# Reading VectorE's target-block register ahead of the messages in the second sweep of a graph network

**Trace summary.** One profiled execution on the slowest core, in us unless ns is written; L12 is line 12 of the kernel. 1 busy time (PEld: TensorE's weight loads), 2 busy tenths in 40 slices (PEclk: granted clock), 3 DMA queues, 4 the chain that ended last, 5 costly groups with the idle time before them and its releaser, 6 DMA issues. The chain is left out here.

```text
span 1156.2 us, 22920 instructions
## 1 busy us (share of the span) xinstructions
PE 910.6 (79%) x5587; PEld 629.2 (54%) x5588; DVE 834.0 (72%) x2121; ACT 510.4 (44%) x1484; POOL 729.7 (63%) x768
## 2 busy tenths in 40 slices
PE   2326546289999995882899999999999999999973
PEld 2223222045555553782676777777777767777653
DVE  8451011067777877861799999999999999999977
ACT  2213121022322222652566666666666666666630
POOL 5777777577777771001677777677767777776710
PEclk9857667689999998886899999999999999999996
DMA  9401011178777773014555554555555555555402
GB/s 335 108 15 34 24 33 43 40 231 242 242 238 241 239 233 63 32 65 162 181 164 176 181 166 160 177 174 166 165 177 175 163 173 175 169 161 178 143 2 91
DMA packets 107467, 171.56 MB, mean 148 GB/s; under 512 B 36038, under 2 KB 79162, under 8 KB 107292
## 3 DMA queue, kind: packets, MB, share of 16 engines
q0 software_dynamic: 31584, 122.92, 33.9%
q1 hardware_dynamic: 72060, 46.71, 13.3%
q10 hardware_dynamic: 3776, 1.38, 0.6%
HBM read 151.61 MB, written 19.35 MB: 148 GB/s over the span
## 5 line engine op out<-in xcount | busy, mean ns | idle before, releaser
L1118 POOL DMA_INDIRECT ring<-tab_d,ed x166 | 160.6, 968 | 69.1 <-issue 31.6
L765 PE MATMUL ps<-ring,aw 128*128 128x512 f32 x332 | 184.4, 643 | 22.6 <-DVE aw L713 14.4
L682 POOL DMA_INDIRECT ring<-xt_d,ed x166 | 158.4, 954 | 58.3 <-issue 43.6
L1128 POOL TENSOR_TENSOR dot<-ring,ed 128x768 f32<-128x768 f32 x83 | 122.2, 1473 | 110.8 <-issue 90.0
L424 POOL DMA_INDIRECT slots_d<-stage,stage_pos x157 | 154.4, 983 | 57.9 <-issue 48.7
L1160 PE MATMUL ps<-oh,mm_sb 128*128 128x128 f32 x1328 | 184.1, 282 | 4.9 <-DVE acc L1301 4.9
L1160 PEld LDWEIGHTS ps<-oh,mm_sb 128*128 128x128 f32 x1328 | 161.0, 192 | 23.3 <-issue 17.7
L1222 ACT ACTIVATE ohs<-oh,ed 128x128 f32<-128x128 f32 x498 | 161.5, 388 | 0.0
L1253 ACT ACTIVATE S_sb<-ps 128x512 f32<-128x512 f32 x166 | 90.1, 595 | 115.2 <-PE ps L1209 115.2
L1162 PE MATMUL ps<-ohs,mm_sb 128*128 128x384 f32 x332 | 134.7, 488 | 0.0
L1276 DVE TENSOR_TENSOR ps<-S_sb,ps 128x1024 f32<-128x1024 f32 x83 | 102.0, 1229 | 17.9 <-ACT S_sb L1253 16.4
(11 more groups left out here) (215 smaller groups left out, 1765.9 us busy)
## 6 DMA issues: line engine op xcount, KB each, us to landing
ilb<-f_d SPq DMA_DIRECT2D x83, 128.0 KB
ed<-slots_d SPq DMA_DIRECT2D x166, 38.0 KB, 3.5
tab_d<-tabrow SPq DMA_DIRECT2D x5, 896.0 KB, 3.7
f_d<-ft SPq DMA_DIRECT2D x83, 38.0 KB
slots_d<-fill SPq DMA_DIRECT2D x7, 418.0 KB, 4.4
ring<-xt_d,ed POOLq DMA_INDIRECT x166, 4.0
hcat<-f_d SPq DMA_DIRECT2D x83, 32.0 KB
s0b<-f_d SPq DMA_DIRECT2D x83, 32.0 KB
```

Of the source, the lines that this page charges most:

```text
L682: gp.indirect_dma_start(xg[:, c, k, :], None, xt_d[:, :], bass.IndirectOffsetOnAxis(ap=ed[:, c, k, JD:JD + 1].bitcast(I32), axis=0))\
L765: pe.matmul(ps[:, 2 * u, :], aw[:, r, k, :], xg[:, c, k, 0:D], start=(alone or k == 0), stop=(alone or k == 1))
L1118: gp.indirect_dma_start(xj[:, r, k, :], None, tab_d[:, :], bass.IndirectOffsetOnAxis(ap=ed[:, c, k, JD:JD + 1].bitcast(I32), axis=0))\
L1128: gp.tensor_tensor(dot[:, u, :, :, :], xj[:, r, :, P:D].rearrange("p k (m n) -> p k m n", m=3), ed[:, c, :, IL + 2:IL + 5].unsqueeze(3).to ...
```

**Old kernel.**

- median of three runs: 1157.99 us
- span of the profiled execution: 1156.2 us
- VectorE (DVE) busy: 834.0 us, 72% of the span
- TensorE (PE) busy: 910.6 us, 79%
- ScalarE (ACT) busy: 510.4 us, 44%
- GpSimd (POOL) busy: 729.7 us, 63%
- accumulation in `acc`, L1301: 88 times, 60.5 us busy, 24.9 us idle before it, of that 16.3 us "issue"
- product of the factors, L1276: 83 times, 102.0 us busy, 17.9 us idle before it, of that 16.4 us for ScalarE's copy L1253

**Task.**

```python
w = ssp(edge_attr @ W_f1) @ W_f2 * (ssp(s0 @ W_s1) @ W_s2)
w1, w2, w3, w4 = jnp.split(w, 4, axis=-1)
x0e, x1e = split_irreps(x[edge_src])
sh0, sh1 = (edge_sh[:, 0], edge_sh[:, 1:4])
out0 = w1 * x0e * sh0[:, None] + w4 * (jnp.einsum('eum,em->eu', x1e, sh1) / jnp.sqrt(3.0))
out1 = w2[:, :, None] * x0e[:, :, None] * sh1[:, None, :] + w3[:, :, None] * x1e * sh0[:, None, None]
edge_feat = merge_irreps(out0, out1)
out = jax.ops.segment_sum(edge_feat, edge_dst, num_segments=old_x.shape[0])
```

**Modification.** A new step `target`, four groups behind like `accumulate`, reads the block's register and keeps it; `accumulate` uses the kept register. The step stands behind `accumulate_first` and ahead of `messages`; `accumulate_first` does nothing outside the last five groups. `value_load`, which `blocks` calls, reads an entry of a table in SBUF into a register of the engine.

```diff
--- before.py
+++ after.py
@@ -1300,8 +1300,14 @@
                     dst_ = acc[:, bass.ds(blk_r, 1), 0:D].rearrange("p b n -> p (b n)")
                     v.tensor_tensor(dst_, dst_, psA, ALU.add).then_inc(acc2_done, 1)
 
+                held = {}
+
+                def target(g, c, n):
+
+                    held[0] = blocks(v, g)[-1]
+
                 def accumulate(g, c, n):
-                    add_sums(g, 1 if mixed(g) else 0, blocks(v, g)[-1])
+                    add_sums(g, 1 if mixed(g) else 0, held[0])
 
                 def accumulate_first(g, c, n):
 
@@ -1331,7 +1337,7 @@
                     v.wait_ge(ed2[c], n * 64)
                     after(v, hid_ready, g - 1)
                     v.tensor_scalar(ohT[:, u, :], ilb[:, c, :], pcol[:, 0:1], None, ALU.is_equal).then_inc(ohT_ready, 1)
-                pipelined(v, (2, scaled_features), (3, one_hot), (3, weights), (4, accumulate_first), (3, messages), (2, softplus), (0, turned_one_hot), (4, accumulate),
+                pipelined(v, (2, scaled_features), (3, one_hot), (3, weights), (4, accumulate_first), (4, target), (3, messages), (2, softplus), (0, turned_one_hot), (4, accumulate),
                           (1, products), ring=U)
 
 
```

**Outcome.** Change in run time: -0.69%.

The changed kernel took 1148.97 us (median of 6 runs, 1145.81 to 1151.86) against 1157.53 us of the kernel before, timed beside it (6 runs, 1156.28 to 1160.33): a ratio of 0.9931 with a 95% interval of 0.9906 to 0.9956, 8.6 us less. The profiled execution has a span of 1146.3 us, against 1156.2 us before.

What follows compares the result with a forecast made beforehand. VectorE and TensorE, both nearly full, bound the second sweep through a loop of two groups; half of 16.3 us of issue, 0.1 us a group or 8 us over 83, would be saved: 1150.0 us, 8 in 10 between 1142.5 and 1158.0.

Steps and rivals of the forecast that it cites:

- The read would run wholly under the product of the factors: In the second sweep, the read placed behind L1276 would be covered entirely by that product's 1.23 us.
- About half of the 16.3 us of issue would reach the end: Of the issue ahead of the accumulation, 0.1 us a group, 8 us over 83 groups, would shorten the kernel.
- a loop over two groups: Prod, TensorE's chain to the factors, the copy, L1276, messages, next prod: losing 0.2 us shortens each group by 0.1 us.
- The read costs 0.34 to 0.68 us: VectorE's register read would take this long, bounds drawn from the vector work or ScalarE activations ahead of reads.
- The strongest way to the other side: Read done only after L1276 ends: 0.35 to 0.6 us ahead of the messages, about 1168 us; slower had chance 0.08.

**Why the prediction was right.**

The main cause of the 8.6 us (1157.53 to 1148.97 us, predicted 1150.0 us in 1142.5 to 1158.0 us) is that VectorE no longer stands still for the register read ahead of the accumulation (L1301): that idle time was 16.3 us in the trace before and 0.2 us after. The read put back at that place, with the new one kept, brought the old time back (1155.33 us, ratio 1.0003 to the kernel before); the read taken away altogether (one read for the whole sweep) gave 1144.87 us. The forecast of how much reaches the end held; the reason given for why the new place hides the read held only at that place. Below, "the sweep" is the time from the first to the last start of L1276, the product of the factors, in one profiled execution.

Step by step:

- **The read would run wholly under the product of the factors (1.23 us).** Right for the 78 groups with one block of 83: there the first message product starts as soon as that product ends. In four of the last groups, which have a block for each tile and so two reads behind another accumulation, 2.9 us of issue came up that the prediction didn't have. With the read moved to behind the messages, ahead of softplus, they were absent, and the kernel took 1146.82 us, the sweep 545.1 us against 547.6 us.
- **About half of the 16.3 us of issue would reach the end, since VectorE and TensorE wait for each other in a loop over two groups.** The share was right: the sweep got 7.3 us shorter (554.9 to 547.6 us), and the wait for ScalarE's copy ahead of L1276 grew from 15.1 to 25.7 us. Other runs show a like share: with the read directly behind softplus the idle time other than ahead of L1276 was 10.0 us longer than before and the sweep 5.1 us longer (560.0 us), and with three reads a group, which added 63.3 us ahead of the first message product, 23.1 us came off the wait ahead of L1276 until next to nothing of it was left, and the rest came through (39.7 us in the sweep). That VectorE's stretch from L1276 to prod, the product that TensorE waits for, is part of what closes the loop was shown by moving turned_one_hot (0.34 us) out of it and into the wait, with the same instructions: the kernel went from 1146.82 to 1136.61 us. That the loop spans just two groups stays argued. The alternation of 6.48 and 6.73 us between starts of L1276 fits it, and is gone after that move, but nothing tested the number. The loop would give at most 0.17 us a group, 14 us over 82; 9.6 us came in the sweep, and TensorE's wait for prod had then fallen to 2.4 us, with TensorE busy for 448.0 of the 450 us from 600 to 1050 us, so that it had next to no slack left.
- **The read costs 0.34 to 0.68 us, and the vector instruction directly ahead of it is its cover.** As a rule this reason was wrong. One read takes about 0.7 us (three in a row behind the 1.23 us of L1276 left 0.80 us idle, two left 0.21 us), a little over the upper bound, and what matters is when VectorE's sequencer gets to it: the cover is all vector work between the last wait that it had to pass and the instruction that the read holds up. At the new place the two reasons give the same, because the wait for ScalarE's copy stands right ahead of L1276 and the read begins only as L1276 does (845.0 and 845.01 us); that the forecast came out by it was in part luck of the place. In the kernel before the read began at 842.8 us, ahead of the start of softplus (842.97) and of turned_one_hot (843.17), and 0.1 us after ScalarE's logarithm ended (842.67), for which softplus waits. In 15 groups of that trace the read followed the logarithm's end by 0.1 to 0.3 us. With only 0.41 us of vector work directly ahead of it, but placed ahead of that wait, the read gave the full gain (1146.82 us, ratio 0.9912), where the prediction's reason would have left 0.1 to 0.2 us of stall a group; directly behind softplus, whose 0.27 us don't cover it, it cost 28.4 us of idle time and the kernel was no faster than before (1159.69 us, ratio 1.0040). The Trainium skill, "TensorE: Matmul & The Clock Gate", section "Architectural detail: the array is 16× 32×32, not 1× 128×128", gives VectorE a queue of eight instructions in strict order; the trace agrees that instructions wait there behind the one in work, with two of them ahead of the read, and shows no more than that.
- **The strongest way to the other side: a read done only once L1276 has ended, about 1168 us.** It didn't happen. In the changed kernel the records of VectorE's queue put a read at 845.0 to 845.7 us, under the L1276 of 845.01 to 846.24 us.

A version that beats both kernels came out of it: the read ahead of softplus and turned_one_hot a group later ahead of the product of the factors took 1136.61 us, ratio 0.9829 (0.9805 to 0.9854) to the kernel before.

**What to carry to other kernels.**

A register read is work of the engine's sequencer. Ask which wait for another engine the sequencer has to pass before it, and how much vector work stands between that wait and the instruction that the read holds up. Ahead of the wait of softplus the read of about 0.7 us was free; behind it, with 0.27 us of work between, it cost 0.37 us a group; behind another wait, with 1.23 us between, it was free again, but two or three reads there were not. Where two engines wait for each other in turn, a part of a saving can come back as a wait (about half here). Fill that wait with work that the other engine doesn't need soon (10 us here, without doing less), but don't bring an instruction ahead of its own inputs: prod ahead of the accumulation, on top of that move, made the kernel 6 us slower. And issue time on an engine that doesn't set the pace is worth nothing: in the first sweep the 27.2 us of it could be moved away, and the kernel took 1147.18 us where it had taken 1146.82 us.

**What was not expected of the hardware.**

The length of turned_one_hot (0.34 us in most groups before), the same instruction on the same shape, isn't constant: its mean was 347 ns before, 377 ns after, 418 ns with a second read at the old place, and 455 ns with two reads ahead of the messages. It goes with GpSimd's gather. Between 600 and 1060 us of these four traces a turned_one_hot that starts 0.50 to 0.70 us behind the start of the gather's issue (L1118) ends 1.06 to 1.08 us behind it, whenever it started (121 of 124 groups): 0.57 us long from 0.50 us on (870.09 us in the trace with the second read at the old place), 0.40 us long from 0.67 us on. One that starts under 0.50 us behind it, or 0.75 us and more, takes 0.33 or 0.34 us (876.74 us, 0.41 us behind), all but one of them. With three reads ahead of the messages every one between 600 and 1060 us starts 0.79 us or more behind, and their mean is 333 ns. What in the gather holds it isn't shown, as no run moved the gather. Nor is the price: the accumulation behind a long one started no later than behind a short one with a read to wait for.

A stall of a read isn't always named issue. With turned_one_hot moved and the read directly ahead of the accumulation, 27.6 us ahead of it are put down to TensorE's sums; in the group at 845.15 us those sums ended at 844.84, while the read's last record stands at 844.9 and the address arithmetic at 845.0. Where such a wait ends later than the engine that it names, look at the queue's records.
